# A fused attention and feed-forward kernel of four streams: other orders of the streams' steps on all five engines

## The chip, the cores and the metric

The kernel runs on one core of a Trainium2 chip. The metric is the device time of one execution in microseconds. The core has five engines with a list of instructions each: TensorE (PE in the profile, with PEld for its weight loads), VectorE (DVE), ScalarE (ACT), GpSimd (POOL) and SyncE (SP), which here only issues DMAs.

## What is computed

The input x holds 16 sequences of 256 tokens with 128 channels, in float32. The reference, cut to what matters:

```python
x = x + ln(attn(ln(x)));  x = x + ln(ffn(ln(x)))        # ln: layernorm over the channels

def attn(x):       # 8 heads of 64, one shared key and value head
    xn = layer_norm(x, norm_g)
    q = l2norm(xn @ Wq) * 4;  k, v = split(xn @ Wkv);  k = l2norm(k) * 4
    return layer_norm(softmax(q @ k.T) @ v @ Wout, out_norm_g)

def ffn(x):        # depth 2, local attention with a window of 64
    for l in range(2):
        q, k, v = split(shift_token(x) @ wqkv[l])
        q, k = rotary_xpos(l2norm(q) * q_scale[l], l2norm(k) * k_scale[l])
        x = x + local_attention(q, k, v) @ wo[l]
        a, g = split((ln(shift_token(x)) * ln_g[l] + ln_b[l]) @ w1[l] + b1[l])
        x = x + (a * gelu(g)) @ w2[l] + b2[l]
    return x
```

The change touches none of this.

## The kernel before

One sequence of 256 tokens (two tiles of 128 partitions) is handled at a time by one of four **streams**. Stream s works on sequences s, 4 + s, 8 + s and 12 + s, in four rounds. Each stream has its own buffers in SBUF and its own two banks of PSUM, `ps[s]`, so streams never wait for each other's data; they only share the engines.

What a stream does is cut into **steps**. For each engine, `parts(s, k)` gives the steps of stream s in round k as generators: `attention_block`, then for each of two layers `layer_attention` and `layer_ffn`, then `last_norm`. A step ends at each `yield`; it first waits on semaphores that steps of the same stream on other engines raise, and then issues one or a few instructions. `steps_of` strings the rounds together.

In which order an engine takes the steps of the four streams is written out in the strings `TURNS`, one for each engine, from L1078 on: each digit is a stream, and `run_streams` takes that stream's next step. An engine runs its list in order. When the step at the head of it waits, everything behind it waits too, also steps of the other streams that could run. There are 1216 digits for TensorE, 1233 for ScalarE, 1124 for VectorE, 448 for GpSimd and 60 for SyncE.

The lines that the prediction names:

- L821 `transposes`: 128x128 blocks turned by the identity, of the normalised input (`y`, `h`) or of queries and keys (`ta`)
- L870, L872, L875: the attention block's projections (keys and values; queries of tile 0 and of tile 1); L401 copies their input to SBUF
- L897 scores of the attention block, L854 `four_heads` (its values and sums), L907 and L913 the turning of the sums and of the repeated inverses, L635 the reciprocal on VectorE, L439 the repeating copy on ScalarE
- L919: a layer's projections of queries, keys and values; L453 copies their input
- L681, L684, L689 on VectorE: the rotary products and the reduction of the squares
- L995: the turning of the probabilities, L1011 and L1021 their product with the values, L1051 and L1064 the feed-forward's two products
- L485 Exp and L518 Gelu on ScalarE, which need different tables
- L341 on GpSimd: the inverse square root of a variance, with L589 on VectorE behind it
- the two moves of V inside SBUF that SyncE issues in `layer_attention` (`vm`)

Of the kernel before, what the change touches and what calls it, by code (L numbers as in the profile page):

```python
# [1072 lines left out]
def nothing():  # L1073
# [3 lines left out]

TURNS = {  # L1078
    "sync": (
        "200133120213011213020323102013221300213301230120213321032013"  # L1080
    ),
    "gpsimd": (
        "0321001122331001000100111001212100303122220233231132233221200000033131311103202120022231331011322223"
        "1030300231331112322233030131001101001010012211022022223113023323122333033002303011101132212202012001"
        "3113332230123201130003233113223232303011000000111111002200222132131122033322313232000300323300013110"
        "1022211222310313112333233122303000211311223322033001010000111202000122112220112212133223333331200330"
        "011013301103102122120121022333303212320333323123"
    ),
    "scalar": (
        "0001012110232200313131121200121020312022330130031100321311031023022332233020013101003210010001011100"  # L1090
        "0111100200202000020212123322311122233201130231330203222212211321232323030110211002021020013133333133"
        "3013200012213310031300002132130011302010213302121112212201302312112122200233223122332301003101333333"
        "2302331031121032001110011030211222003312122311001210103123322320203331021323001232302010010203010131"
        "0031300010112103320213310220011211021122121321220313020233022223223233012233331203011300313313321320"
        "3221313301121200210010103112323321100131203000030110101202303112212212320222201302101132332223323030"
        "0301133330330122313023030111002110103130013231202110211010322133222322032332330023300130131020022101"
        "0002233010113301003021202013101211200101212113221321311222133020333203022223033132020121323020213303"
        "0300331203030032213102011002002031313231122010300130131221122111131132220321310132312033332223230333"
        "3223321220103032031130000020021012120313313110011001120122310233222112211322101320233022332230032312"
        "0011300000011001002100200213031200331012113221122113222211022012122231223312223130133023331333010102"  # L1100
        "1302020103121003313331313331032110012021113321003212311120001011002230002320321123123212223230021033"
        "021133323221332333333333232223333"
    ),
    "vector": (
        "0030212103001011212232333100112301032101001000001001020301120111010130120001120211100132022232202230"
        "0022113323230312223332330130202032231331321201200011000120003212331123100111130103003213223300121300"
        "2212321132133231310202202212313323202200101013030003331301012023312103131121112211323222322002223321"
        "1333333301013010330123102000101000110011020110112030032001212110110222323211222321210323020222323330"
        "0332210313312320333333101010012033202301311120202110211113230013212200002113131323211202203001313332"
        "2323022320102213120301011200113311100303301320033020231321113223300222222133313322333322010310303301"  # L1110
        "2120000100003010113100111001210201200220103122123211123212132231210022333232202333333101200232031333"
        "2030001000130321002132300000022111123130201301211130322322311222212311103011231301233333322223322030"
        "1333120331230003000010012102211311312130212110312323222323333310202212303030312100021010100003202111"
        "1002000102102301110102222112211112202201232032122121320323223333333330131021332023333100001100120020"
        "0113113213230111113001132322111100202323213120020321012232330322230332320131310210230330331310330233"
        "021122332321322331223333"
    ),
    "tensor": (
        "0020111023020311312102213021021033201301031013120310231100232323010011020130021002031211113000322020"
        "1001020200202313223231303012302330320112002012122112132230213101120021211010200101123223133332331321"  # L1120
        "2013031330132330320332002031312012002013310201211213002131200012322112102030123123113203023302312113"
        "0321322131010310320322012312312012331010310310011232320003231321001230202100103121312321003010302221"
        "3031231020323012100221201133301003223102131002023233102320210133212101103120131203233212312223011312"
        "3203210123230302313133130232320103001301021010130212120103021321001103011132222220310303112303002322"
        "3320311301312301032203010132323133121013021203021023211203332032032003101301301020123212102201301313"
        "2002203203031212120001231203213113131202103303310230002021001132230203212200112010331023313221302301"
        "3123022120223133012312333103200303200112021233111033010312321321103313000232312322130102302123021001"
        "1302303201210231203322131101333012012310210300232212121201330123021100232323103201210020211301001230"
        "2201100203102320020112212313033220201011322332232132133112133230012010120303102201110012110030113222"
        "3132331311331322332311002231032133201230102003031003130212321130123203010113210020233232211233133323"  # L1130
        "2333223223233333"
    ),
}
# [50 lines left out]
```

## Time and profile before

| what | value |
|---|---|
| median of 3 runs | 1022.24 us (1022.10 to 1024.68) |
| the profiled execution's own time | 1026.69 us |
| its span, first to last instruction | 1024.9 us |
| TensorE busy | 948.1 us (93%) |
| weight loads busy | 671.1 us (65%) |
| VectorE, ScalarE, GpSimd busy | 766.8, 765.4, 620.3 us |
| mean granted clock of TensorE | 0.985 |

The profile is of one execution. Its span is 1.8 us below its own time. A matmul's end is modelled, so TensorE's busy time is an upper reading. "Idle before" in a row is the time in which the engine had nothing in hand, with the instruction that ended the wait behind the arrow. The granted clock is a share of TensorE's full speed of 2.4 GHz; it is 1.0 or 0.5 (1.2 GHz) at any moment.

### The profile page before, as it was taken

Reading aid. Unit: us, or ns where it says so; the run is one execution under the profiler, and the core shown is the slowest. Engines: PE = TensorE matmul, PEld = TensorE weight load, DVE = VectorE, ACT = ScalarE, POOL = GpSimd, SP = SyncE. Lnnn points to the kernel's source line nnn. Section 1 sums busy time; section 2 is a strip of 40 time slices with the busy share of each in tenths; the row PEclk is TensorE's granted clock in tenths of the full one; section 3 lists DMA queues with packets and bytes.
Section 4 is the critical chain, followed back from the end, with each engine's and each line's share of the span. In section 5 each row is a group of like instructions: output and inputs, shape, how many; then the busy total and the mean of one; then the engine's idle time right before and its main releaser. Section 6 shows DMA issues by size and latency. Waiting matters only on the chain.

```text
span 1024.9 us, 24661 instructions
## 1 busy us (share of the span) xinstructions
PE 948.1 (93%) x9496; PEld 671.1 (65%) x9496; DVE 766.8 (75%) x2268; ACT 765.4 (75%) x2163; POOL 620.3 (61%) x479
## 2 busy tenths in 40 slices
PE   5997889999998999999999999999899989998996
PEld 3664667667765666667776566777687656676775
DVE  5259967886758978887756989888756797797665
ACT  3745686899765778888797587888976568978883
POOL 5218775885523875778433668769732387758752
PEclk9999899999999999999999999999899999999999
DMA  6000110000000000000000011000000001000100
GB/s 195 2 2 1 32 32 2 12 22 17 7 2 12 23 17 19 9 23 12 22 1 7 1 32 28 12 12 22 12 12 6 1 12 27 3 11 2 32 12 21
DMA packets 16374, 18.63 MB, mean 18 GB/s; under 512 B 4437, under 2 KB 11393, under 8 KB 16257
## 3 DMA queue, kind: packets, MB, share of 16 engines
q1 hardware_dynamic: 16257, 17.06, 6.3%
q8 instruction: 75, 1.23, 0.5%
q14 instruction: 42, 0.34, 0.1%
HBM read 6.56 MB, written 2.10 MB: 8 GB/s over the span
## 4 chain that ended last, share of the span: by engine, by line
PE 65%; ACT 18%; DVE 13%; issue 2%; POOL 1%; DMA 0%; SPq 0%; POOLq 0%; DVEq 0%; ACTq 0%
PE ps L919 12%; PE ps L854 7%; PE ps L821 7%; ACT ta L485 7%; PE ps L842 6%; PE ps L1051 6%; PE ps L897 5%; PE ps L995 4%; PE ps L952 3%; PE ps L1064 3%; PE ps L1021 3%; PE ps L1011 2%; DVE nmax L710 2%; DVE ta L681 2%; DVE tb L684 2%
## 5 line engine op out<-in xcount | busy, mean ns | idle before, releaser
L341 POOL TENSOR_TENSOR rstd<-arg,halfpow 128x2 f32<-128x2 f32 x96 | 70.0, 731 | 233.1 <-DVE arg L585 170.2
L919 PE MATMUL ps<-wqkv_s,xT 128*128 128x512 f32 x384 | 201.2, 623 | 10.7 <-ACT xT L453 7.2
L485 ACT ACTIVATE ta<-ps,nmax 128x128 f32<-128x128 f32 x512 | 182.6, 388 | 26.2 <-DVE nmax L710 25.6
L363 POOL TENSOR_TENSOR ta<-ta,tb 128x512 f32<-128x512 f32 x128 | 165.8, 1307 | 55.5 <-DVE tb L684 55.1
L367 POOL TENSOR_TENSOR rn<-sm,halfpow 128x16 f32<-128x16 f32 x64 | 190.5, 2980 | 3.4 <-DVE sm L696 2.5
L374 POOL TENSOR_TENSOR ta<-ta,rsm 128x512 f32<-128x512 f32 x128 | 139.7, 1101 | 59.2 <-DVE rsm L715 58.9
L485 ACT ACTIVATION_READ_ACCUMULATOR ta<-ps,nmax 128x1 f32 x512 | 116.5, 228 | 0.0
L681 DVE TENSOR_TENSOR ta<-ps,tab 128x512 f32<-128x512 f32 x128 | 87.8, 686 | 30.0 <-ACT tc L462 29.6
L821 PE MATMUL ps<-ident,ta 128*128 128x128 f32 x672 | 98.8, 278 | 9.9 <-DVE ta L703 7.1
L710 DVE TENSOR_REDUCE nmax<-ps 128x4 f32<-128x512 f32 x128 | 84.2, 682 | 26.5 <-PE ps L952 25.9
L1051 PE MATMUL ps<-xT,w_s 128*128 128x256 f32 (+1 forms) x384 | 100.2, 390 | 2.9 <-ACT xT L512 2.7
L821 PEld LDWEIGHTS ps<-ident,ta 128*128 128x128 f32 x672 | 77.5, 142 | 36.8 <-DVE ta L703 15.5
L462 ACT ACTIVATE tc<-ps 128x512 f32<-128x512 f32 x128 | 76.3, 610 | 28.8 <-PE ps L919 16.1
L703 DVE TENSOR_TENSOR ta<-ta,rn 128x512 f32<-128x512 f32 x128 | 94.9, 762 | 0.8 <-POOL rn L367 0.5
L919 PEld LDWEIGHTS ps<-wqkv_s,xT 128*128 128x128 f32 x384 | 62.9, 195 | 45.4 <-issue 18.7
L429 ACT ACTIVATE ta<-ps 128x512 f32<-128x512 f32 x128 | 69.3, 606 | 30.5 <-PE ps L897 30.1
L350 POOL TENSOR_TENSOR rn<-sm,halfpow 128x9 f32<-128x9 f32 x32 | 57.4, 1802 | 49.6 <-DVE sm L614 49.2
L684 DVE TENSOR_TENSOR tb<-ps,tab 128x512 f32<-128x512 f32 x128 | 87.1, 680 | 0.0
L995 PE MATMUL ps<-ident,ta 128*128 128x128 f32 x512 | 78.2, 282 | 7.6 <-ACT ta L485 6.0
L689 DVE TENSOR_REDUCE ss<-tc 128x8 f32<-128x512 f32 x128 | 83.1, 673 | 0.0
L1051 PEld LDWEIGHTS ps<-xT,w_s 128*128 128x128 f32 (+1 forms) x384 | 64.1, 180 | 25.7 <-issue 7.9
L995 PEld LDWEIGHTS ps<-ident,ta 128*128 128x128 f32 x512 | 59.4, 144 | 31.5 <-ACT ta L485 13.6
(113 smaller groups left out, 1975.8 us busy)
## 6 DMA issues: line engine op xcount, KB each, us to landing
tb<-tb SPq DMA_DIRECT2D x64, 128.0 KB, 2.3
xin<-in_L_attn_x_dram SPq DMA_DIRECT2D x16, 128.0 KB, 2.2
out_dram<-x SPq DMA_DIRECT2D x16, 128.0 KB, 1.7
wqkv_s<-in_L_ffn_wqkv_dram SPq DMA_DIRECT2D x2, 768.0 KB, 7.4
w_raw<-in_L_ffn_w_dram SPq DMA_DIRECT2D x1, 682.0 KB
wo_s<-in_L_ffn_wo_dram SPq DMA_DIRECT2D x1, 512.0 KB, 9.8
wq_s<-in_L_attn_Wq_dram SPq DMA_DIRECT2D x1, 256.0 KB, 3.0
wout_s<-in_L_attn_Wout_dram SPq DMA_DIRECT2D x4, 64.0 KB
```

What stands on the lines that cost most here:

```text
L363: pool.tensor_tensor(t1[s][:, t, this], t1[s][:, t, this], t2[s][:, t, this], ALU.add).then_inc(qk_rot[s], 1)
L367: pool.tensor_tensor(rn[s][:, t, :], sm[s][:, t, :], halfpow[:, 0:2 * HEADS], ALU.pow).then_inc(rn_ready[s], 1)
L374: pool.tensor_tensor(probs, probs, rsm[s][:, t, e, :].unsqueeze(2).broadcast_to([P, PAIRS, P]), ALU.mult).then_inc(pn_ready[s], 1)
L485: ins = act.activation(pb[s][:, t, e, c, :], BK[:, e, cols(c)], ACT.Exp, bias=nmax[s][:, t, e, c:c + 1], accum_out=psm[s][:, t, e, c:c + 1])
L681: dve.tensor_tensor(t1[s][:, t, this].rearrange("p (h d) -> p h d", d=DH), heads, cs, ALU.mult)
L684: dve.tensor_tensor(t2[s][:, t, this].rearrange("p (h b d) -> p h b d", b=2, d=DH // 2), turned, sn, ALU.mult).then_inc(qk_t[s], 1)
L703: dve.tensor_tensor(by_head(qk[s][:, t, this]), by_head(t1[s][:, t, this]), rn[s][:, t, part * HEADS:(part + 1) * HEADS].unsqueeze(2).broa ...
L710: dve.tensor_reduce(nmax[s][:, t, e, :], BK[:, e, :].rearrange("p (c n) -> p c n", c=PAIRS), AX_X, ALU.max, negate=True).then_inc(mx_ready ...
L821: ins = pe.transpose(dst[:, cols(c)], src[:, cols(c)], ident[:, :])
L919: return pe.matmul(BK[:, bank, :], shifted(t), wqkv_s[l][:, part * INNER:(part + 1) * INNER], start=True, stop=True)
L995: ins = pe.transpose(BK[:, bank, cols(c)], pb[s][:, t, e, c, :], ident[:, :])
L1051: ins = pe.matmul(BK[0:n, c % 2, part * TOK:(part + 1) * TOK], w1_s[l][:, part * HID + c0:part * HID + c0 + n], xT[s][:, 1:TOK + 1], start ...
```

## The change

The five strings are replaced by others with the same digits in another order. Each stream's own steps keep their order on every engine; operations, waits, signals and buffers stay. 42 of SyncE's 60 steps, 221 of GpSimd's 448, 556 of ScalarE's 1233, 489 of VectorE's 1124 and 521 of TensorE's 1216 stand at another place of their list, most of them one or two places away and none more than 14. SyncE's and GpSimd's strings are whole here, the others are cut to lines in which they differ.

```diff
--- before.py
+++ after.py
@@ -1077,57 +1077,57 @@
 
 TURNS = {
     "sync": (
-        "200133120213011213020323102013221300213301230120213321032013"
+        "100322130123120130202313103212003112032302133201012310230213"
     ),
     "gpsimd": (
-        "0321001122331001000100111001212100303122220233231132233221200000033131311103202120022231331011322223"
-        "1030300231331112322233030131001101001010012211022022223113023323122333033002303011101132212202012001"
-        "3113332230123201130003233113223232303011000000111111002200222132131122033322313232000300323300013110"
-        "1022211222310313112333233122303000211311223322033001010000111202000122112220112212133223333331200330"
-        "011013301103102122120121022333303212320333323123"
+        "0123001122331001001010110001201210301232220232331233122233120000003133111131200222002211331031223233"
+        "2100330021331112322233300131000101011100102210210222223311033233212233300320301131001231212120100021"
+        "3312203212332103301030231313223232303011000000111111002200222132131120233331223322000300332030110130"
+        "1212022122113033112333232123030300213111223322030300110000112020100211122220112212332213333331203030"
+        "110133001103101212222001213230321223330333321323"
     ),
     "scalar": (
-        "0001012110232200313131121200121020312022330130031100321311031023022332233020013101003210010001011100"
...
-        "021133323221332333333333232223333"
+        "0001012110322023310131121002210132012022031330031100331101231023302323230210031213200110000100110010"
...
+        "001332332213321333333333232223333"
     ),
     "vector": (
-        "0030212103001011212232333100112301032101001000001001020301120111010130120001120211100132022232202230"
...
-        "021122332321322331223333"
+        "0010123200301101212223333100113021203100101000010231101000001121010101200031120021110310222232203202"
...
+        "102111323232320233223333"
     ),
     "tensor": (
-        "0020111023020311312102213021021033201301031013120310231100232323010011020130021002031211113000322020"
...
-        "1302303201210231203322131101333012012310210300232212121201330123021100232323103201210020211301001230"
...
+        "0001211032203101312102210231023130210301031013120310231100323230100121230012100003011221110030320122"
...
+        "0102303201210231320223131101333012012103201300232212121201330120131200232323120120130020211030101230"
...
         "2333223223233333"
     ),
 }
```

## Rows read from the trace of the kernel before

**Rows 1.** The page's part 1: busy us of each engine, share of the span, instructions.

```profile
PE 948.1 (93%) x9496; PEld 671.1 (65%) x9496; DVE 766.8 (75%) x2268; ACT 765.4 (75%) x2163; POOL 620.3 (61%) x479
```

**Rows 2.** The page's part 4: the chain that ended last, shares of the span by engine.

```profile
PE 65%; ACT 18%; DVE 13%; issue 2%; POOL 1%; DMA 0%; SPq 0%; POOLq 0%; DVEq 0%; ACTq 0%
```

**Rows 3.** Timeline of PE, 8 to 20 us: start us, us, engine, line, operation, [idle before].

```profile
8.85 0.66 PE L821 MATMUL ps<-ident,y 128*128 128x128 f32 x2 [8.85 <-DVE y L589]
...
14.48 1.91 PE L875 MATMUL ps<-wq_s,xT 128*128 128x512 f32 x2
...
17.29 0.71 PE L870 MATMUL ps<-wkv_s,xT 128*128 128x128 f32 x4 [0.47 <-ACT xT L401]
17.84 1.02 PE L872 MATMUL ps<-wq_s,xT 128*128 128x512 f32 x2
```

**Rows 4.** Windows in us: length, busy us of each engine, granted clock, DMA share, GB/s.

```profile
8.00:20.00 12.00, 8.86 (x25) 4.61 (x26) 7.11 (x28) 5.34 (x14) 5.39 (x6) 1.00 0.81 258
62.00:98.00 36.00, 30.62 (x254) 18.67 (x252) 31.55 (x100) 16.59 (x39) 20.60 (x14) 0.95 0.00 1
345.00:364.00 19.00, 16.07 (x167) 10.77 (x156) 15.57 (x47) 16.20 (x66) 14.20 (x10) 0.94 0.19 50
443.00:454.00 11.00, 9.13 (x101) 5.65 (x99) 10.19 (x29) 10.95 (x41) 5.98 (x4) 1.00 0.18 41
936.00:946.00 10.00, 6.89 (x20) 3.81 (x19) 9.79 (x30) 7.53 (x28) 6.99 (x5) 0.83 0.00 0
1001.00:1025.00 24.00, 15.71 (x132) 12.57 (x130) 13.05 (x60) 7.73 (x14) 4.12 (x6) 0.91 0.06 23
```

**Rows 5.** Groups by line of ACT, by form: count | busy us, mean ns | idle before.

```profile
L518 ACT ACT_TABLE_LOAD x32 | 41.1, 1283 | 0.6
```

**Rows 6.** Timeline of PE, 68 to 92 us.

```profile
76.45 1.98 PE L919 MATMUL ps<-wqkv_s,xT 128*128 128x512 f32 x4 [0.68 <-ACT xT L453]
79.82 2.84 PE L919 MATMUL ps<-wqkv_s,xT 128*128 128x512 f32 x6 [1.38 <-ACT xT L453]
82.50 0.38 PE L907 MATMUL ps<-ident,tc 128*128 128x128 f32 x2
...
89.41 0.69 PE L913 MATMUL ps<-ident,tc 128*128 128x128 f32 x2 [2.42 <-ACT tc L439]
89.89 1.92 PE L919 MATMUL ps<-wqkv_s,xT 128*128 128x512 f32 x2
```

**Rows 7.** Timeline of DVE, 68 to 92 us.

```profile
73.22 1.28 DVE L589 SCALAR_TENSOR_TENSOR h<-x,mv,rstd 128x128 f32<-128x128 f32 x4 [0.81 <-POOL rstd L341]
...
87.51 0.20 DVE L635 RECIPROCAL rsm<-ps 128x8 f32<-128x8 f32 x1
```

**Rows 8.** Timeline of PE, 354 to 366 us.

```profile
357.31 0.66 PE L995 MATMUL ps<-ident,ta 128*128 128x128 f32 x4 [1.11 <-ACT ta L485]
...
360.43 0.44 PE L821 MATMUL ps<-ident,h 128*128 128x128 f32 x2 [0.37 <-DVE h L589]
361.75 3.68 PE L919 MATMUL ps<-wqkv_s,xT 128*128 128x512 f32 x4 [0.89 <-ACT xT L453]
```

**Rows 9.** Timeline of PE, 443 to 454 us.

```profile
448.74 0.44 PE L821 MATMUL ps<-ident,y 128*128 128x128 f32 x2 [0.64 <-DVE y L589]
449.94 1.12 PE L919 MATMUL ps<-wqkv_s,xT 128*128 128x512 f32 x2 [0.76 <-DVE tb L684]
```

**Rows 10.** Timeline of PE, 936 to 946 us.

```profile
940.05 0.44 PE L821 MATMUL ps<-ident,y 128*128 128x128 f32 x2 [2.27 <-DVE y L589]
941.33 1.38 PE L1051 MATMUL ps<-xT,w_s 128*128 128x256 f32 x4 [0.84 <-ACT xT L512]
942.49 1.91 PE L919 MATMUL ps<-wqkv_s,xT 128*128 128x512 f32 x2
```

**Rows 11.** Timeline of POOL, 1000 to 1025 us.

```profile
1011.03 1.36 POOL L341 TENSOR_TENSOR rstd<-arg,halfpow 128x2 f32<-128x2 f32 x2 [8.43 <-DVE arg L585]
```

**Rows 12.** The page's part 6: DMA issues, count, KB each, median us to landing.

```profile
tb<-tb SPq DMA_DIRECT2D x64, 128.0 KB, 2.3
```

More of the change, by code:

```diff
@@ L1093 @@
[L1093 to L1097, printed above, removed]
@@ new lines @@
+        "0111100200022000020121223111232312223320103130233203222212211321223320031310211002201020031313333113"
+        "3303020021210331301300001232010311300201210323121111223220102312112221200233223122332031003101333332"
+        "0332033121312013001110011302012212003312310112012101031223322320233031032321012323002010012000310310"
+        "1031300100112313200233021102011121022211221311220331200332022223223233012233332101013300313331321232"
+        "0211333103212010210003110112332310120131030200030110112003230111222212230222201103011223332223323030"
@@ new lines @@
+        "0301133330331202133023001310012110101330013231202110121010321332222322032323033032300213130001022101"
+        "0002321030131300103200230211101210210012111213221321231122130302332303022220313332200123320210213033"
+        "0300331200330032213120101002031023203101312210300110331221122111313112220213301132302133233222330333"
+        "3223312102320021103330000020021201123013133110011001120122013232322112211223102130320322332233020123"
+        "1001000000130101002000201120331020130123112321122131222210122012122231223321212313023033331333010201"
@@ L1103 @@
+        "1002302103211003313331313331031102012112103312210320311111200001002230002320312121332213222032023132"
+        "001332332213321333333333232223333"
     ),
     "vector": (
-        "0030212103001011212232333100112301032101001000001001020301120111010130120001120211100132022232202230"
-        "0022113323230312223332330130202032231331321201200011000120003212331123100111130103003213223300121300"
-        "2212321132133231310202202212313323202200101013030003331301012023312103131121112211323222322002223321"
@@ L1113 @@
[L1113 to L1116 removed]
+        "0010123200301101212223333100113021203100101000010231101000001121010101200031120021110310222232203202"
+        "1122003323230233332232300131220023213331321220100011002100003223013113120111110303003213223300213122"
@@ new lines @@
+        "0201311312332231310321020222213332202001201013000303331301012023312103131121112213132222322002223231"
+        "1333333301013010303123120000101110000011201010210030132001212011110222322321122132231023020222323330"
+        "0332210313312302333333101010021032320311123012200112111103230031201220002113131323212002302013313132"
+        "3230232220021211303120012100113101030313301230033020231321211323300222222133313332332232010130303301"
+        "2120000010003010311100111120001201202021013023212211123211232232110023023233223233313301002233201333"
@@ L1117 @@
+        "3200000101013230003123200000022111123130023111100123223323212221212311103031132310123333322223020332"
+        "1333211033020030000113100202211311312123012113210233222323333310202122300303311200201101000200012311"
+        "1002000102102301110102222112211110222201320232122213203232213333333331310021332032333100001100210000"
+        "2113113210233111101301312312111200202323121321020320022132333022233032201313310220133033330101333232"
+        "102111323232320233223333"
     ),
     "tensor": (
-        "0020111023020311312102213021021033201301031013120310231100232323010011020130021002031211113000322020"
@@ L1130 @@
-        "3132331311331322332311002231032133201230102003031003130212321130123203010113210020233232211233133323"
+        "0001211032203101312102210231023130210301031013120310231100323230100121230012100003011221110030320122"
+        "0010020200132202323123310030323230321102002012122112132202310131201021112010200101222313133233332321"
+        "1013033130123330320323003102101230202101330021211213020132100012322112010320123123113023203320312113"
+        "0332231211010312302032012312310123310103210310011322023002313231100230202100103211232030113013200223"
@@ new lines @@
+        "0302112310323011202202110313301203032102131302200233102320120123321101103210113320221213322231321323"
+        "0013210133320202313133130323021203001301021100130122120310022131010100311132222220310303121303002322"
+        "3230311013313010322023010132321333121010231203120023121203302303232003101310031020123212110220301312"
+        "0320230323210011020211023203211313013121300321330230000221010132320203212200121100133023322311302313"
+        "0132022120322331021313233103200303020112021233110313031132021320110123330021332321201023012323012301"
@@ L1131 @@
+        "0102303201210231320223131101333012012103201300232212121201330120131200232323120120130020211030101230"
+        "2021010201302020302112213213033220210011322332213231213132133230120010120301203021110012110030112322"
+        "3133231311331322322311003231201313330220102003031003131202321130120023310132012020133231221323133323"
         "2333223223233333"
```

20 lines of the change are left out of this document (removed).

## The prediction

> **What bounds the kernel now.** I read the engines' busy times first [rows 1]: the tensor engine is busy 948.1 of 1024.9 us, the next two engines 75% each. So TensorE is idle for 76.8 us in all, and that is the stock from which a better order can pay. The chain that ended last says the same from the other end [rows 2]: 65% of it lies on TensorE, and the rest on links where TensorE waits for one of the others. No operation changes, so the 948 us of matmul work stay; what an order can change is the 76.8 us, plus what the half-speed clock costs. The chip time can therefore fall by a few per cent at the very most, and it can rise without such a bound.
>
> Where do the 76.8 us lie? The program starts with 8.85 us before the first transposition, whatever the order [rows 3]. Six stretches, which I chose for the walk below, hold 112.0 - 87.3 = 24.7 us [rows 4]; 24.0 - 15.7 = 8.3 of these are the last 24 us, where one stream alone is left. That leaves 16.4 us in the five walked stretches and about 76.8 - 8.0 - 24.7 = 44.1 us in the rest of the kernel.
>
> **The change, part by part.** The strings of turns hold the same number of each digit, so each stream's own steps keep their order, and every step is issued with its waits. Only the interleaving of the four streams moves: 521 of TensorE's 1216 steps stand elsewhere (273 earlier, 248 later), 556 of ScalarE's 1233, 489 of VectorE's 1124, 221 of GpSimd's 448, 42 of SyncE's 60. Most of them move by one or two places. Each engine takes its list in order, so a step placed too early holds back everything behind it, and one placed too late delays its readers.
>
> *Table loads.* ScalarE loads a table whenever Gelu and Exp follow each other in its list. The profile has 32 loads of 1.283 us ahead of Gelu [rows 5] and as many ahead of the other functions. Going through both strings, I count 64 changes between the two before and 64 after. Cost of this part: 0.
>
> *The start (8 to 20 us).* Before, stream 2's transpositions (L821, 0.4 us) stand between stream 0's two query projections, L872 and L875, the second of which starts at 14.48 [rows 3]. Now L875 follows L872 directly, then stream 1's transpositions, then stream 2's. TensorE then idles 0.47 us for stream 1's copied input (L870 at 17.29). With the new order stream 1's transpositions run 0.43 us sooner, its copy too, and stream 2's transpositions fill the hole. Gain 0.4 us; between 0 and 0.5, the hole.
>
> *62 to 98 us.* Here the new TensorE list runs stream 3's four heads (L854) ahead of stream 2's, and puts stream 2's only behind the first projections of streams 0 and 1. The 1.38 us before L919 at 79.82 [rows 6] close, because the 2.8 us of these L854 stand there; but with that work gone from its old place, TensorE waits about 1.2 us at 72.6 for stream 0's normalised input, which VectorE makes with the first two of four L589 from 73.22 to 73.8 [rows 7]. So far -0.3 us. Then the new VectorE list takes both reciprocals (L635, the first run at 87.51 [rows 7], though L907 had its sums in PSUM at 82.9 [rows 6]) ahead of the rotary products of stream 0. The two repeating copies L439 move forward with them, and the 2.42 us of TensorE idle before L913 at 89.41 vanish. Behind that idle time a pair of L919 matmuls takes 1.92 us, where a pair at full clock takes 1.02 [rows 3], and L913 takes 0.69 for 0.44: 1.15 us more that would go too. Against this 3.6 us stand new waits: stream 0's second-tile projections and transpositions now wait for VectorE work queued behind stream 1's, and walking VectorE's list with 0.69 and 0.68 us products and 0.63 us reductions I get 0.4 + 1.0 + 1.3 us. Together with the first half: -0.3 - 3.6 + 2.7 = -1.2 us. Bounds: -3.9 if the waits do not come, +2.4 if the clock falls anyway and no gap is saved.
>
> *345 to 364 us.* The new list puts L897 of stream 3 first and then stream 2's transpositions (L821, at 360.43), with stream 0's two blocks L995 behind them [rows 8]. Stream 2's input comes no sooner, since VectorE's list is the same there. TensorE idles from about 357.3 to 360.4, 3.1 us in place of 1.11 + 0.37 + 0.37. The two L995 blocks (0.6 us each) then fill the 0.89 us before L919 at 361.75 and stick out by 0.35 us. Cost 0.35 us; between 0 and 1.3, if they fill nothing.
>
> *443 to 454 us.* Stream 3's transposition and its two feed-forward steps (L1051) come ahead of stream 2's L919. The idle pieces of 0.64 and 0.76 [rows 9], and one of 0.3 behind them, turn into two of about 1.2 and 0.7. Cost 0.2 to 0.3 us, I take 0.3.
>
> *936 to 946 us.* The 2.27 us before L821 at 940.05 stay: all of TensorE's steps up to that one stand where they stood. Directly behind it the new list has stream 2's L919, which is ready then, since it needs only a rotary product that VectorE ends at 939.2 by its place in the list, and this fills the 0.84 us before L1051 at 941.33 [rows 10]. Gain 0.8 us; between 0 and 0.84.
>
> *The end.* TensorE's last 21 steps and ScalarE's last 18 stand as before. GpSimd's list lets stream 1's last rstd pass stream 3's, where before it ran behind it, though its statistics were ready long before (it is the second of the two there) [rows 11], and VectorE ends stream 1 sooner; stream 0's last addition moves 14 places back, into a spot just ahead of stream 2's statistics. Neither is on stream 3's chain, which ends the kernel and waits for its own links alone. Cost 0; what covers it is the idle time of GpSimd (8.43 us there) and VectorE; if it went, stream 3's chain would get 0.4 us longer, one addition.
>
> *SyncE's list.* 64 moves of V inside SBUF take 2.3 us from issue to landing [rows 12]; a list in another order can hold one behind another stream's wait. Their only reader, L1021, comes behind the same stream's scores, softmax and transpositions. Cost 0, at most one landing of 2.3 us in a place.
>
> The sum of what I walked is -0.4 - 1.2 + 0.35 + 0.3 - 0.8 = -1.75 us out of 16.4 us of idle time, or 11%. For the 44.1 us that I did not walk the same 11% would be -4.9 us, nothing at all is 0, and holes like the one at 360 that nothing fills would be a loss (the last rival, +11). I take -2.4, half of the walked rate: the walked stretches are the nearest rows, but 62 to 98, where most of the gain lies, belongs to the first round and its tables, and does not recur. Total -4.2 us. The profiled execution took 1026.69 us (span 1024.9, 1.8 us around it) and would be 1022.5; it lies 4.4 us above the median of the runs, so against 1022.24 I forecast 1018.0.
>
> **A rule that speaks for more.** TensorE's matmuls are busy 93% of the span, its weight loads 65% [rows 1]. The Trainium skill (Perfetto Trace Analysis, "Identifying the Most-Contended Engine") says that matmul occupancy is a bad measure of headroom and that the weight loads' share is the better one. By that rule 35% of TensorE would be open to a better order, and not 7%; what follows from it is the second rival below.
>
> **The rivals.** *Nothing to measure.* Each stretch that I walked came out within 1.2 us of where it was; if the rest cancels, the time stays at 1020 to 1025, say 1022. For it: only one of the gains is over a microsecond. Against: the new lists agree with each other. Where a stream's step goes forward on TensorE, its producer mostly goes forward as well, as in 62 to 98, so the waits shrink more often than they grow.
>
> *Much faster.* The matmul time is itself stretched, and the new order takes away most of the half-clock stretches. In 62 to 98 the granted clock is 0.95, in 345 to 364 it is 0.94 and in 936 to 946 it is 0.83 [rows 4]; after each of the gaps of 2.42, 0.89 and 2.27 us the next L919 runs at the lower of the two levels, 1.2 GHz [rows 6, 8, 10]: 1.92 us for a pair that takes 1.02, 3.68 for four that take 1.98. If the three cost 1.5 us each and go, and an eighth of the 44.1 us outside the walk goes as well, then 3 x 1.5 + 5.5 + 1.75 gives 12 us: 1010.
>
> *Slower.* A TensorE step that was drawn forward holds the engine while ready work stands behind it. Its place is the one in 345 to 364, where TensorE idles 3.1 us with stream 0's L995 ready; this was paid back there only because another hole followed. Where none follows, the price is the added 1.2 us, and 1.7 us more where the clock falls behind the longer hole (3.68 us for four L919 [rows 8]). 273 steps were drawn forward. If one in 30 of them, nine places, costs 1.2 us, that is 11 us and with the gains above about +9: 1031. It decides from the fourth such place on, where 4.2 us are used up.
>
> **How the numbers follow.** About 0.3% (3.1 us) is what a measurement of this kernel can tell from no change. I give the forecast's case 0.36, nothing to measure 0.30, much faster 0.12 and slower 0.22. The forecast's case lies close to the bound, so faster by over 0.3% is 0.36 + 0.12 less a little that falls within: 0.46; within 0.3% 0.31; slower 0.23. Eight in ten of this lie between 1009, just beyond the much faster case, and 1029, most of the way to the slower one. Both signs have weight; the forecast's own range is 1014 to 1021.
>
> **What would show it.** Right: the idle before L913 near 89 is gone and the granted clock in that stretch is 1.0; L919 follows L821 directly at 940; an idle piece of some 3 us stands before stream 2's L821 near 360; 64 table loads; TensorE idle in all about 73 us and its busy time about 946. Wrong: TensorE idle over 80 us, or more stretches at the lower clock than before, or waits of TensorE for VectorE that grow beyond those that fall. A busy time of TensorE that falls by more than 3 us would mean that the clock, and not the gaps, carries the result.

## The result and the profile after

| | before | after |
|---|---|---|
| median | 1022.3 us (12 runs, 1021.8 to 1024.7) | 1018.1 us (12 runs, 1013.9 to 1022.2) |
| the profiled execution's own time | 1026.69 | 1022.21 |
| its span, mean granted clock | 1024.9, 0.985 | 1020.4, 0.986 |
| TensorE busy, idle | 948.1, 76.8 | 943.0, 77.4 |

The ratio is 0.9953 (0.9933 to 0.9972): 0.5% faster, by 4.2 us where 4.2 were forecast. The chances lay on the right side, and the sum came out; its parts did so only in part. A second measurement of both kernels, further down, gives 0.9930 (0.9908 to 0.9951), so the two sizes that agree here agree more closely than the change itself repeats.

The page's part 1 and the chain of the changed kernel by engine:

```profile
PE 943.0 (92%) x9496; PEld 668.8 (66%) x9496; DVE 762.7 (75%) x2268; ACT 765.3 (75%) x2163; POOL 613.8 (60%) x479
```

```profile
PE 60%; ACT 20%; DVE 16%; issue 2%; POOL 2%; DMA 0%; SPq 0%; POOLq 0%; DVEq 0%; ACTq 0%
```

Against [rows 1] TensorE's busy time fell by 5.1 us, while its idle time did not fall at all, and against [rows 2] 5% of the chain moved from TensorE to the engines that it waits for. Part of the gain is therefore not a matter of gaps. The page's waits of TensorE, summed, say where the idle time went: those for VectorE grew from 31.2 to 34.2 us, and those for ScalarE fell from 36.5 to 34.0. The table loads stayed 64.

The stretches of [rows 4] in the changed kernel, with the same columns:

```profile
8.00:20.00 12.00, 9.05 (x27) 4.72 (x28) 7.04 (x28) 5.81 (x14) 5.79 (x6) 1.00 0.83 266
62.00:98.00 36.00, 30.30 (x258) 18.50 (x258) 32.52 (x104) 18.36 (x44) 20.68 (x15) 1.00 0.06 15
345.00:364.00 19.00, 15.84 (x177) 10.45 (x178) 14.11 (x45) 13.87 (x49) 9.95 (x9) 0.82 0.09 24
936.00:946.00 10.00, 8.02 (x32) 5.21 (x33) 8.84 (x22) 7.51 (x23) 7.81 (x6) 0.83 0.00 0
```

TensorE's timeline from 62 us on:

```profile
68.68 2.00 PE L897 MATMUL ps<-qT,kT 64*128 64x256 f32 x16 [1.65 <-ACT ta L429]
71.85 1.93 PE L854 MATMUL ps<-ta,v 128*32 128x256 f32 x32 [1.17 <-ACT ta L429]
...
75.91 2.84 PE L919 MATMUL ps<-wqkv_s,xT 128*128 128x512 f32 x6 [0.67 <-ACT xT L453]
78.68 1.93 PE L854 MATMUL ps<-ta,v 128*32 128x256 f32 x32
...
85.38 0.38 PE L913 MATMUL ps<-ident,tc 128*128 128x128 f32 x2
...
88.34 1.12 PE L919 MATMUL ps<-wqkv_s,xT 128*128 128x512 f32 x2 [0.86 <-DVE tb L684]
90.35 1.26 PE L821 MATMUL ps<-ident,ta 128*128 128x128 f32 x8 [0.88 <-DVE ta L703]
```

The L854 at 78.68 fills the old hole, L913 at 85.38 has lost its 2.42 us [rows 6], and the new waits of 1.17, 0.86 and 0.88 us are those that were walked as 1.2, 1.0 and 1.3.

The same engine near 355 and near 938 us:

```profile
351.06 1.14 PE L897 MATMUL ps<-qT,kT 64*128 64x256 f32 x8
355.36 0.69 PE L821 MATMUL ps<-ident,h 128*128 128x128 f32 x2 [3.16 <-DVE h L589]
355.84 1.92 PE L995 MATMUL ps<-ident,ta 128*128 128x128 f32 x8
357.54 3.57 PE L919 MATMUL ps<-wqkv_s,xT 128*128 128x512 f32 x4
...
937.65 0.60 PE L821 MATMUL ps<-ident,y 128*128 128x128 f32 x2 [2.27 <-DVE y L589]
938.05 3.46 PE L919 MATMUL ps<-wqkv_s,xT 128*128 128x512 f32 x4
941.34 1.03 PE L1051 MATMUL ps<-xT,w_s 128*128 128x256 f32 x4
```

The hole ahead of L821 is 3.16 us (3.1 walked) and what follows it runs at the lower clock, as before the change [rows 8]. At 938 the hole of 2.27 stayed and L919 closed the 0.84 behind it [rows 10], as forecast.

**Where the time came from.** I took places at which both TensorE lists have handed out the same steps, and read how much earlier the changed kernel is there. It leads by 3.4 us at 145 us of the kernel before, by 4.9 at 325, 6.4 at 712, then only 1.8 at 724, 2.5 at 929, and 4.5 at the end. So there are three things to explain: the lead of the first 150 us, the 4.6 us lost near 710, and what the last part brings.

The lost time is read between two rows that both kernels have: the four L919 of one stream, and the 32 L1021 behind them. TensorE's timeline before, with DVE's L585 there:

```profile
715.08 1.98 PE L919 MATMUL ps<-wqkv_s,xT 128*128 128x512 f32 x4
...
727.03 1.15 PE L1021 MATMUL ps<-tc,tb 128*64 128x64 f32 x32
713.48 0.41 DVE L585 TENSOR_SCALAR arg<-mv 128x2 f32<-128x2 f32 x1
```

And after, with VectorE and GpSimd just ahead of it:

```profile
708.70 1.98 PE L919 MATMUL ps<-wqkv_s,xT 128*128 128x512 f32 x4
711.72 0.66 PE L995 MATMUL ps<-ident,ta 128*128 128x128 f32 x4 [1.03 <-ACT ta L485]
713.60 0.66 PE L995 MATMUL ps<-ident,ta 128*128 128x128 f32 x4 [1.23 <-ACT ta L485]
715.87 0.67 PE L821 MATMUL ps<-ident,y 128*128 128x128 f32 x2 [1.61 <-DVE y L589]
716.32 1.91 PE L919 MATMUL ps<-wqkv_s,xT 128*128 128x512 f32 x2
...
725.15 1.15 PE L1021 MATMUL ps<-tc,tb 128*64 128x64 f32 x32
707.10 1.84 DVE L585 TENSOR_SCALAR arg<-mv 128x2 f32<-128x2 f32 x1
708.86 0.67 DVE L689 TENSOR_REDUCE ss<-tc 128x8 f32<-128x512 f32 x1
709.45 1.27 DVE L710 TENSOR_REDUCE nmax<-ps 128x4 f32<-128x512 f32 x2
705.66 2.03 POOL L374 TENSOR_TENSOR ta<-ta,rsm 128x512 f32<-128x512 f32 x2
707.65 1.26 POOL L363 TENSOR_TENSOR ta<-ta,tb 128x512 f32<-128x512 f32 x1
```

The distance, which I call D, is 11.95 us before and 16.45 after. Three orders meet in it. GpSimd takes two L374 ahead of L363, back to back; an L585 on 128x2 elements takes 1.84 us beside them. VectorE then takes L689 ahead of L710, on which ScalarE's Exp waits, and with it TensorE's L995. TensorE takes L821 of stream 0 ahead of stream 1's L1011, and half-speed matmuls stand behind the three holes.

### The profile page after: what moved, and what is told of

Read it like the earlier page. It is cut to its first block, busy times and chain, and to the rows that moved or that the text cites. A ratio compares the mean times of both kernels' runs of the same rounds, so it can differ in the third digit from the quotient of the medians.

```text
span 1020.4 us, 24661 instructions
## 1 busy us (share of the span) xinstructions
PE 943.0 (92%) x9496; PEld 668.8 (66%) x9496; DVE 762.7 (75%) x2268; ACT 765.3 (75%) x2163; POOL 613.8 (60%) x479
## 4 chain that ended last, share of the span: by engine, by line
PE 60%; ACT 20%; DVE 16%; issue 2%; POOL 2%; DMA 0%; SPq 0%; POOLq 0%; DVEq 0%; ACTq 0%
PE ps L919 10%; ACT ta L485 8%; PE ps L854 7%; PE ps L821 6%; PE ps L842 6%; PE ps L897 6%; PE ps L1051 5%; PE ps L995 3%; PE ps L952 3%; PE ps L1064 3%; PE ps L1021 2%; DVE nmax L710 2%; DVE ta L681 2%; DVE tb L684 2%; PE ps L1011 2%
## 5 line engine op out<-in xcount | busy, mean ns | idle before, releaser
L919 PE MATMUL ps<-wqkv_s,xT 128*128 128x512 f32 x384 | 200.9, 623 | 4.7 <-ACT xT L453 2.6
L363 POOL TENSOR_TENSOR ta<-ta,tb 128x512 f32<-128x512 f32 x128 | 163.2, 1287 | 62.0 <-DVE tb L684 61.6
L341 POOL TENSOR_TENSOR rstd<-arg,halfpow 128x2 f32<-128x2 f32 x96 | 69.9, 729 | 210.4 <-DVE arg L585 151.8
L374 POOL TENSOR_TENSOR ta<-ta,rsm 128x512 f32<-128x512 f32 x128 | 136.9, 1079 | 71.3 <-DVE rsm L715 71.0
L710 DVE TENSOR_REDUCE nmax<-ps 128x4 f32<-128x512 f32 x128 | 84.7, 681 | 27.3 <-PE ps L952 27.1
L821 PE MATMUL ps<-ident,ta 128*128 128x128 f32 x672 | 97.9, 278 | 5.7 <-DVE ta L703 5.2
L821 PEld LDWEIGHTS ps<-ident,ta 128*128 128x128 f32 x672 | 77.2, 142 | 33.1 <-DVE ta L703 15.6
L462 ACT ACTIVATE tc<-ps 128x512 f32<-128x512 f32 x128 | 76.0, 608 | 20.3 <-DVE sm L696 11.3
L703 DVE TENSOR_TENSOR ta<-ta,rn 128x512 f32<-128x512 f32 x128 | 90.2, 731 | 0.3 <-issue 0.2
L995 PE MATMUL ps<-ident,ta 128*128 128x128 f32 x512 | 78.5, 282 | 10.7 <-ACT ta L485 8.3
L919 PEld LDWEIGHTS ps<-wqkv_s,xT 128*128 128x128 f32 x384 | 63.4, 195 | 36.8 <-issue 19.5
L689 DVE TENSOR_REDUCE ss<-tc 128x8 f32<-128x512 f32 x128 | 82.9, 673 | 0.0
L995 PEld LDWEIGHTS ps<-ident,ta 128*128 128x128 f32 x512 | 57.8, 142 | 34.9 <-ACT ta L485 19.3
```

The lines of the kernel that those rows point to most:

```text
L363: pool.tensor_tensor(t1[s][:, t, this], t1[s][:, t, this], t2[s][:, t, this], ALU.add).then_inc(qk_rot[s], 1)
L374: pool.tensor_tensor(probs, probs, rsm[s][:, t, e, :].unsqueeze(2).broadcast_to([P, PAIRS, P]), ALU.mult).then_inc(pn_ready[s], 1)
L703: dve.tensor_tensor(by_head(qk[s][:, t, this]), by_head(t1[s][:, t, this]), rn[s][:, t, part * HEADS:(part + 1) * HEADS].unsqueeze(2).broa ...
L710: dve.tensor_reduce(nmax[s][:, t, e, :], BK[:, e, :].rearrange("p (c n) -> p c n", c=PAIRS), AX_X, ALU.max, negate=True).then_inc(mx_ready ...
L821: ins = pe.transpose(dst[:, cols(c)], src[:, cols(c)], ident[:, :])
L919: return pe.matmul(BK[:, bank, :], shifted(t), wqkv_s[l][:, part * INNER:(part + 1) * INNER], start=True, stop=True)
```

## The experiments

All are other strings of turns; each list was exchanged only between places where both orders have handed out the same steps. They were measured in three sets of four kernels, each beside the kernel before on the same chip: it took 1023.8 us in the first set, 1024.3 in the second, 1025.1 in the third. So ratios to it are given, and across sets they are only good to about 0.2%: three programs that were measured twice gave 0.9953 and 0.9930, 0.9947 and 0.9943, 0.9911 and 0.9895.

**The first 150 us alone.** SyncE's first 8 digits, GpSimd's 49, ScalarE's 149, VectorE's 128 and TensorE's 135 are new, all others old. SyncE's line, against before:

```diff
-        "200133120213011213020323102013221300213301230120213321032013"
+        "100322130213011213020323102013221300213301230120213321032013"
```

> The new order on all five engines for about the first 150 us (135 of TensorE's steps), the old order from there on. Theory A, the gain is made in the first round, where stretches at the lower clock go: the changed kernel is 3.4 us ahead there, so -3.4 us against the kernel before, about 1018.9. Theory B, the gain comes evenly from filled holes over the whole span: 150/1025 of 4.2 us, so -0.6 us, about 1021.7.

1026.0 us (12 runs), ratio 1.0005 (0.999 to 1.002). Alone, the first part brings nothing that can be measured; the theory that the whole gain is made there fell. But its profile does not say that the new order is worthless there. It leads the kernel before by 6.0 us at 146 us, and by 3.4 at 158, for directly behind the place where the lists change over TensorE waits three times for GpSimd:

```profile
146.80 0.63 PE L995 MATMUL ps<-ident,ta 128*128 128x128 f32 x4 [0.99 <-POOL ta L374]
152.81 0.66 PE L995 MATMUL ps<-ident,ta 128*128 128x128 f32 x4 [1.14 <-POOL ta L374]
153.90 0.63 PE L995 MATMUL ps<-ident,ta 128*128 128x128 f32 x4 [0.43 <-POOL ta L374]
```

Neither the kernel before nor the change has these waits. GpSimd follows its old list there and is not ahead enough for a TensorE that is 6 us early: it starts the L374 behind the first wait only 1.2 us sooner than in the kernel before (145.62 for 146.80). So this kernel understates the first part by up to 2.6 us.

**The rest alone.** The opposite: those digits old, all others new. Against the changed kernel:

```diff
-        "100322130123120130202313103212003112032302133201012310230213"
+        "200133120123120130202313103212003112032302133201012310230213"
```

> The old order for about the first 150 us, the new order from there on. Theory A: only what the changed kernel's trace gains behind 150 us, -1.1 us, about 1021.2. Theory B: 875/1025 of the gain, -3.6 us, about 1018.7.

1019.5 us (12 runs), ratio 0.9968 (0.9949 to 0.9987). Most of the gain is in the rest. With the old order in front, this kernel's profile also leads by 3.9 us at 150 us: a lead of the size of the change's 3.4 can come from the clock alone. The kernel before has half-speed stretches at 89, 109, 126 and 140 us, the change at 125 and 136, this one at 135 only.

**The block near 710 us in the old order,** on GpSimd, ScalarE, VectorE and TensorE, all else as in the change. TensorE's line (the others stand further down):

```diff
-        "0132022120322331021313233103200303020112021233110313031132021320110123330021332321201023012323012301"
+        "0132022120322331021313233103200303020112021233111033031132021320110123330021332321201023012323012301"
```

> The changed kernel with a short block near 710 us in the old order on four engines (3 steps of TensorE, 12 of ScalarE, 10 of VectorE, 5 of GpSimd). In its trace the changed kernel loses 4.6 us there against the one before, in three holes of 1.03, 1.23 and 1.61 us and a stretch at the lower clock behind them. Theory A, the loss is made by this block and is not given back later: about 4 us faster than the changed kernel, 1014. Theory B, TensorE's later holes absorb it: at most 1 us faster, 1017 to 1018.

1016.0 us, ratio 0.9934 (0.9917 to 0.9951); D is 12.05, so of the 4.5 us lost there 4.4 are back, and the median is the lowest of its set. It lies between the two theories, and the ratio can't be told from the change's (0.9953 and 0.9930).

**Four TensorE steps near 355 us in the old order** (L995 ahead of stream 2's L821):

```diff
-        "0332231211010312302032012312310123310103210310011322023002313231100230202100103211232030113013200223"
+        "0332231211010312302032012312310123310103210310011322023002313231100230202100103211232030113010302223"
```

> The changed kernel with four of TensorE's steps near 355 us in the old order, so that stream 0's L995 run before stream 2's transposition. The hole of 3.16 us splits into smaller ones. Theory A, as in the prediction, the hole is paid back at once except for 0.35 us: 1017.8. Theory B, the long hole also brings the lower clock, which goes with it: 1.7 to 2 us faster than the changed kernel, 1016.2.

1017.9 us, ratio 0.9944 (0.9927 to 0.9961). TensorE's timeline of it:

```profile
354.59 0.44 PE L821 MATMUL ps<-ident,h 128*128 128x128 f32 x2 [0.37 <-DVE h L589]
355.92 1.98 PE L919 MATMUL ps<-wqkv_s,xT 128*128 128x512 f32 x4 [0.89 <-ACT xT L453]
```

The pieces of before are back and the clock stays up: 1.98 us for the four L919, where the change takes 3.57 and the kernel before took 3.68 [rows 8]. From the second L952 near 350 us to the next L1021 x32 it is 20.3 us here, 22.0 before, and 21.4 to 23.0 in nine profiles with the hole of 3.16 us. All nine have half-speed matmuls behind the hole; the three profiles with the new lists and these four old steps have none. Nor do the old steps bring them by themselves. The profile of the first part alone has the kernel before's pieces here, and full speed behind them:

```profile
358.28 1.98 PE L919 MATMUL ps<-wqkv_s,xT 128*128 128x512 f32 x4 [0.89 <-ACT xT L453]
```

Of five profiles with the old steps only that of the kernel before fell here, and the other four take 20.3 us. The gain isn't all kept: in two of the three with the new lists around the old steps TensorE falls to the lower clock near 442 us instead, which three of the nine with the hole do too. On the median alone it can't be told from the change.

**GpSimd's block alone in the old order:**

```diff
-        "1212022122113033112333232123030300213111223322030300110000112020100211122220112212332213333331203030"
+        "1212022122310313112333232123030300213111223322030300110000112020100211122220112212332213333331203030"
```

> The change with six GpSimd steps near 710 us in the old order (stream 3's L363 ahead of stream 1's two L374). The changed kernel loses 4.6 us against the kernel before between TensorE's steps 841 and 853; with all four lists' block in the old order it lost none of it. Theory P (GpSimd's order is the origin: while it runs L374 twice and L363 back to back, VectorE's little L585 takes 1.84 us): the loss falls to 1.5 us or less, L585 takes under 0.5 us there, and the median falls by about 2, to 1016. Rival V (VectorE's L689 drawn ahead of L710 is the origin) and rival T (TensorE's L821 drawn ahead of L1011): the loss stays at 3.5 us or more, median 1018.

1017.5 us, ratio 0.9925 (0.9906 to 0.9943). D is 13.11 and L585 takes 0.86 us: it starts beside the one L374 and ends with it, and GpSimd's next instruction, L341, needs its result, so nothing can go ahead of it.

**VectorE's block alone in the old order:**

```diff
-        "3200000101013230003123200000022111123130023111100123223323212221212311103031132310123333322223020332"
+        "3200000101013230003123200000022111123130023111100123223323212221212311103011231301233333322223020332"
```

> The change with ten VectorE steps near 710 us in the old order (L710 ahead of the drawn-forward L689). Theory P: the loss of 4.6 us stays at 3.5 or more, since L585 is still held behind GpSimd's work. Rival V: ScalarE's Exp (L485) no longer waits 3.06 us, TensorE's holes of 1.03 and 1.23 us before L995 close, and the loss falls to about 2 us, the hole before L821 and the lower clock behind it. Rival T: loss 3.5 or more.

1018.5 us, ratio 0.9935 (0.9917 to 0.9953). D is 13.31. L585 took 0.61 us, although GpSimd's two L374 and L363 stood beside it as in the change: no theory had that.

**TensorE's and ScalarE's block alone in the old order** (ScalarE's line; TensorE's is the one above):

```diff
-        "0300331200330032213120101002031023203101312210300110331221122111313112220213301132302133233222330333"
+        "0300331200330032213120101002031023203101312210300110331221122111131132220321301132302133233222330333"
```

> The change with three TensorE and twelve ScalarE steps near 710 us in the old order (stream 1's L1011 ahead of stream 0's L821). Theory P and rival V: L1011 fills part of the 1.61 us before L821, at most 0.6 us back, and the loss stays near 4. Rival T: the hole before L821 goes and with it the half-speed L919 behind it, 1.6 + 0.9 = 2.5 us back, the loss falls to about 2.

1019.2 us, ratio 0.9947 (0.9929 to 0.9966). D is 14.00, and L585 took 0.64 us here too. Each of the three edits seemed to give back 2.4 to 3.3 of 4.5 us, which can't all be its own doing. Two of them can't touch GpSimd's order, and yet L585 was short. So it had to be asked whether L585 is a matter of chance.

**Both, the block and the four steps, in the old order:**

> The change with the whole block near 710 us in the old order and, besides, TensorE's four steps near 357 us (L995 of stream 0 ahead of stream 2's L821). Each part alone gave 1016.0 and 1017.9 against 1023.8 before and about 1018.7 for the change. If the two are independent (theory S): 1015.5, 0.8% under the kernel before, since the hole near 357 alone was worth 0.5. If the second only moves the wait to the next place (theory M): 1016.0 to 1016.5, no different from the block alone.

1015.4 us, ratio 0.9911 (0.9892 to 0.9929); D is 12.09.

**The changed kernel once more:**

> The changed kernel once more, so that the others of this set can be compared with it on the same chip: 1018 to 1019. On VectorE's L585 near 707 us: if its 1.84 us belong to the order, every profile of this program shows 1.8 to 1.9 there and TensorE's holes of 1.03, 1.23 and 1.61 behind it; if it is chance from run to run, it is 0.6 in some.

1017.4 us, ratio 0.9930 (0.9908 to 0.9951). The block by TensorE's and VectorE's timelines:

```profile
708.95 0.66 PE L995 MATMUL ps<-ident,ta 128*128 128x128 f32 x4 [1.05 <-ACT ta L485]
710.83 0.66 PE L995 MATMUL ps<-ident,ta 128*128 128x128 f32 x4 [1.23 <-ACT ta L485]
713.10 0.44 PE L821 MATMUL ps<-ident,y 128*128 128x128 f32 x2 [1.61 <-DVE y L589]
704.31 1.87 DVE L585 TENSOR_SCALAR arg<-mv 128x2 f32<-128x2 f32 x1
```

D is 16.47. Long again: twice in two, which leaves the question open.

**TensorE's and ScalarE's block once more,** the same program as above:

> The kernel e7_pe once more (TensorE and ScalarE in the old order near 710 us, VectorE and GpSimd as in the change). There L585 took 0.64 us with the same two lists on both sides, although it starts 1.42 us behind GpSimd's L374, as in the change (1.44). If a few tens of ns decide, and the same way in each run of one program: 0.64 again and a loss of 1.9 between TensorE's steps 841 and 853. If it is chance from run to run: perhaps 1.85.

1019.5 us. Its timelines of VectorE and TensorE:

```profile
704.29 1.87 DVE L585 TENSOR_SCALAR arg<-mv 128x2 f32<-128x2 f32 x1
708.95 0.66 PE L995 MATMUL ps<-ident,ta 128*128 128x128 f32 x4 [1.06 <-ACT ta L485]
```

L585 is 1.87 where it was 0.64 in the first run of the same program, the hole of 1.06 us is there where it was not, and D is 15.23 against 14.00. The expectation that one program gives one value fell: it is chance from run to run, and worth 1.2 us.

**The last part, from 929 us on, in the old order:** SyncE's last 8 digits, GpSimd's 38, ScalarE's 106, VectorE's 107, TensorE's 109. GpSimd's line, against the change:

```diff
-        "110133001103101212222001213230321223330333321323"
+        "110133001103102122120121022333303212320333323123"
```

> The change with the last part of all five lists (from about 929 us on: SyncE's last 8 digits, GpSimd's 38, ScalarE's 106, VectorE's 107, TensorE's 109) in the old order. Theory E (the changed kernel's last part is better in its gaps: it came 2.0 us nearer its end than the kernel before from TensorE's step 1105 on, and two other profiles with the new lists 3.0 and 3.1): this kernel takes 2 to 3 us longer than the change, 1020.5 to 1021.5 where the change itself measures 1018.5. Rival C (those 2 to 3 us were a matter of where the clock fell in one profile): no difference, 1018.5.

1020.9 us, ratio 0.9951 (0.9932 to 0.9971), 3.5 us above the change in the same set; the intervals of the two overlap. In the profiles, from the L1021 near 928 us to TensorE's last L1064, it is 88.6 us before and with the first part alone, 89.6 here, and 85.4 or 86.5 in all eleven profiles with the new lists there: the last part is worth 2 us at least. Of the block near 710, which is new here:

```profile
708.39 0.61 DVE L585 TENSOR_SCALAR arg<-mv 128x2 f32<-128x2 f32 x1
713.65 0.66 PE L995 MATMUL ps<-ident,ta 128*128 128x128 f32 x4 [1.23 <-ACT ta L485]
715.12 0.44 PE L821 MATMUL ps<-ident,y 128*128 128x128 f32 x2 [0.81 <-DVE y L589]
```

The three orders are those of the change, L585 was short by chance, and D is 12.86: the block lost 0.9 us instead of 4.5. Of the three holes the first is gone and the third is halved, and no half-speed matmul follows (L919 at 715.39 takes 1.02 us for a pair, 1.91 in the change). This also reads the three partial edits anew: where L585 is short, D is 12.86 with no edit at all, 13.31 with VectorE's and 14.00 with TensorE's and ScalarE's, so these two bring nothing by themselves there. Where L585 is long, TensorE's and ScalarE's gives back 1.2 us (15.23 for 16.45), half of what theory T wanted; VectorE's was never caught with a long L585. GpSimd's brings that L585 isn't long, in four profiles of four. Theory V has no profile for it and T at most that half; P held in its direction, but what it called the order's doing is a draw that the order allows: of eight profiles with the new GpSimd order there L585 was long in five.

**Both once more, beside the change:**

> The kernel e9_both once more, beside the changed kernel on the same chip: 1015.4, and 3 us (0.3%) under the change. Of the 4.6 us lost near 710 us none here; the rest of the difference to the change is the 0.5 us of the hole near 357.

1013.7 us (5 runs, 1013.0 to 1016.2), ratio 0.9895 (0.9878 to 0.9912), against 0.9930 (0.9908 to 0.9951) for the change on the same chip. This order beats the kernel before by 1.05%; against the change it is 0.35% by the ratios, whose intervals just touch.

All fourteen profiles side by side, sorted by what stands in the block near 710 (us):

| kernel | L585 | D | span | granted clock | idle |
|---|---|---|---|---|---|
| before | 0.41 | 11.95 | 1024.9 | 0.985 | 76.8 |
| the first part alone, all old here | 0.41 | 11.95 | 1019.0 | 0.993 | 79.8 |
| block old | 0.85 | 12.05 | 1014.2 | 0.993 | 75.2 |
| both old | 0.87, 0.87 | 12.09, 12.10 | 1013.2, 1014.4 | 0.993, 0.993 | 74.8, 75.2 |
| GpSimd old | 0.86 | 13.11 | 1013.1 | 0.994 | 76.5 |
| VectorE old | 0.61 | 13.31 | 1017.3 | 0.988 | 75.5 |
| TensorE and ScalarE old | 0.64, 1.87 | 14.00, 15.23 | 1015.3, 1017.8 | 0.991, 0.990 | 76.7, 76.6 |
| block new, last part old | 0.61 | 12.86 | 1021.6 | 0.985 | 77.6 |
| block new: the change | 1.84, 1.87 | 16.45, 16.47 | 1020.4, 1015.2 | 0.986, 0.994 | 77.4, 77.4 |
| block new: the rest alone | 1.86 | 16.46 | 1016.6 | 0.994 | 78.5 |
| block new: four steps old | 1.85 | 16.94 | 1016.6 | 0.989 | 76.1 |

## Why the prediction came out

**The number.** That 4.2 us met 4.2 is in part luck. The change measured again was 0.70% under the kernel before, about 7 us, and of the terms below several were missed on either side.

**The stock.** "Idle in all about 73 us and its busy time about 946" failed: 77.4 and 943.0, and 77.4 again in the change's second profile. Holes that closed were replaced by others, and one sign that the prediction had named for being wrong stood: TensorE's waits for VectorE grew, by 3.0 us on balance. The prediction's own sentence says what a busy time that falls by more than 3 us means, but the clock is only part of it. TensorE was busy for 25.7 us at half speed before and for 22.2 after, and half of the difference, 1.7 us, is my estimate of what that took. Why the rest of the busy time fell stays open. Nor does the clock carry the result as a whole: in the last set, on one chip, the one run of the change at each of the mean clocks 0.986, 0.988 and 0.991 is 3.0, 4.7 and 4.5 us faster than the runs of the kernel before at the same clock.

**8 to 20 us.** Right: 0.4 us expected, L872 now starts at 17.36 for 17.84 [rows 3]. None of it is left at 61 us in this profile, where the lead is 0.15. But in the others the lead there is 0.1 to 1.2 us, and 0.8 with the old order in front, so a gain of 0.4 at the start can't be told from one profile.

**62 to 98 us.** The walk was right within 0.4 us a hole, except for the unforeseen 1.65 us before L897 at 68.68. The gain of 1.2 us is there in this pair of profiles, whose lead grows from 0.15 to 1.2 us; but 1.15 of it were the half-speed matmuls behind L913, taken from one profile, and in other profiles TensorE falls elsewhere in the first 150 us. TensorE's idle time in the stretch did not fall, 5.7 us for 5.4. What the two terms of the first part (1.6 us) are worth in the end stays open. Alone it measured 1.0005, which would be nothing, but with the waits behind the changeover. From the other side, the change at 0.9953 against the rest alone at 0.9968 leaves 1.5 us for it, within the noise.

**345 to 364 us.** The hole was 3.16 us as walked and the gaps cost about 0.35 us as booked. What the upper bound of 1.3 left out is that the hole brings the lower clock each time. The kernel before had half-speed matmuls at the same place in its profile, so between these two nothing new was paid; but that was the one of five profiles with the old steps that had them. Against the other four the change pays 1.1 to 2.6 us, where 0.35 was booked. This is the term of the walk that was mis-sized.

**443 to 454 and 936 to 946 us.** The walk was right: holes of 1.09 and 0.70 us (1.2 and 0.7 walked; a third of 0.53 behind them was not), and L919 directly behind L821. Of the 0.8 us booked for the latter only 0.4 are there at 951 us, since four L919 now run at the lower clock (3.46 us) where a pair did [rows 10].

**The end.** "Cost 0" holds for the last 17 us, where the lead stays 4.5. But the lists of the last part as a whole, which the walk left out between 946 and 1001, bring 2 us from 929 on: after the 0.4, steps of 0.8 us each by 983 and by 1002.

**The 44 us not walked.** The walked stretches behind 150 us and these 2.4 us made 2.55 us together. What came was 1.1 us between the two first profiles, 3.2 with the change's second profile, and by the rest alone 4.3 from its median or 3.3 from its ratio: the term is of the right order and no more can be said, for it is a sum of opposites, gains of 0.6 to 1.3 us each by 189, 311, 325 and 746 us and 2 in the last part, and a loss of 4.5 at 710. That loss is the mechanism of the slower rival: the waits are 3.9 us for 1.1, where the rival priced 1.2 more, and the clock costs the 1.7 that it named. It wanted four such places to decide, and the kernel has this one and the smaller one at 355. Its cause went a way that the rival did not name: the steps drawn forward stand beside a small VectorE operation that GpSimd holds up.

**Much faster.** The half-speed stretches did not go away, though one did: that near 737 us before, at 731 with the first part alone, is in none of the twelve profiles with the new lists there. One came at 716 us behind the long L585, one at 361 stayed at 354, and those of the first 150 us come and go from run to run.

**The rule on headroom.** The Trainium skill (Perfetto Trace Analysis, "Identifying the Most-Contended Engine") names the weight loads' share among its measures of headroom. Weight loads stayed at 65 to 66%, and the best of these orders took 1.05%. No run here came near a headroom of 35%; TensorE's gaps, 7.5% of the span, were the nearer guide to what an order can take, and still far above it.

## To carry to other kernels

A hand walk of the lists gives the holes to a few tenths of a us, but a walked gain counts only where it isn't made of half-speed matmuls in a single profile: take a second profile, or a kernel with one part of the change, before booking them. A step may be drawn forward over ready work only where its input is sure to be in time; the two places here where it wasn't cost up to 2.6 and 4.5 us, the largest gain in one place 2. And of a change with many parts, the lead at places that both orders share tells where it pays: with two of them taken back the gain was 1.05% where the change on the same chip had 0.70%, a difference just at the edge of the noise. A kernel that takes only one part of a change can lose at the changeover what the part brings, so its profile is read there first.

## What the runs showed of the chip

A 128x2 TENSOR_SCALAR of VectorE, 0.2 us in the mean of its 80 executions, took 0.6 or 1.8 us beside GpSimd's tensor operations on 128x512 elements. The new order did not invent this: the kernel before has one of 1.18 us at 629.9, which the change has not, but TensorE had ready work there and did not wait. In the change it began at 707.10, while the two L374 ran, and ended at 708.94, when L363 ended at 708.91. In the runs with 0.61 to 0.64 us it ended as L374 did. Where a single L374 stood there, behind L363, it took 0.85 to 0.87 in all four profiles, and 0.41 in the kernel before. The Trainium skill (SBUF — State Buffer, "SBUF: two separate sides") says that the port pair which the two engines share is an exclusive lock: where a VectorE instruction needs it, whichever of the two starts first has it for its whole instruction. That this L585 needs the pair is inferred from its durations; so read, these rows agree with the page, and add that VectorE does not always get in between two of GpSimd's instructions. That the short or long outcome is decided from run to run was measured in one program (0.64 and 1.87).

The spread of this kernel's runs goes largely with the clock. The changed kernel's 12 runs go from 1022.2 us at a mean granted clock of 0.986 to 1013.9 at 0.993, and the kernel before in the first set from 1028.0 at 0.983 to 1021.6 at 0.991. What decides in which runs TensorE falls to the lower level in the first 150 us stays open; behind the hole of 3.16 us it fell in nine of nine, and behind the smaller gaps of the old steps (1.11, 0.37, 0.37 and 0.89 us) in one of five.
